# Four graph layers on one core: the two middle layers run as one pipeline, constants and first pairs a phase ahead

## What was changed

Phases 1 and 2, before two calls with a barrier between them, are one block of instructions. Between their loops stands a cycle that both share: stage B of layer 1 on the last pair alternates with stage A of layer 2 on the first pair, on every engine. The six places for split weights, most of a stage's buffers, its PSUM banks and the residual's places serve both layers; the residual takes 4 pair places of 8 in these phases, and four pair places hold layer 2's constants and the two stages' contexts. The first pair of phases 1, 2 and 3 is normalised at the end of the phase before, and each phase's constants are loaded in the phase before. The arithmetic of a pair is the same. Line prefixes are those of the diff, "..." marks what is cut.

```diff
+class GraphConstants(Constants):
+
+
+    BIASES = {1: ["l1_bl{}", "l1_br{}", "l1_bs{}"], 2: ["l2_b{}"]}
+
+    def __init__(self, core, kind, places, columns):
+        dram, names = core.dram, self.BIASES[kind]
+        n = len(names)
+        self.biases = [[places[:, n * j + i, :] for i in range(n)] for j in range(2)]
+        self.gamma, self.beta = places[:, 2 * n, :], places[:, 2 * n + 1, :]
+        self.gammaT, self.betaT = columns[:, 0, :], columns[:, 1, :]
+        copies = [(self.biases[j][i], dram[b.format(j)].partition_broadcast(P))
+                  for j in range(2) for i, b in enumerate(names)]
+        copies += [(self.gammaT, dram[f"l{kind}_gammaT"]), (self.betaT, dram[f"l{kind}_betaT"]),
+                   (self.gamma, dram[f"l{kind}_gamma"].partition_broadcast(P)),
+                   (self.beta, dram[f"l{kind}_beta"].partition_broadcast(P))]
+        super().__init__(core, kind, copies)
...
-    def finish(self, sp, store):
+    def finish(self, sp, store, is_last):
 
 
         pairs = self.core.pairs
-        ahead = self.core.x_ahead = bool(self.core.weights.next)
+        ahead = self.core.x_ahead = not is_last
...
                 if is_first:
+                    if isinstance(k, int) and k == NP - 1:
+                        norm.dve_moments(dve, NP, 0)
                     take_o(k, 1, place)
                     take_result(k, 0, spot(k, FIRST_OUT))
...
-            norm.dve_moments(dve, 0, 0)
-            core.weights.dve_low(dve, 0, 1)
+            if is_first:
+                norm.dve_moments(dve, 0, 0)
+                norm.dve_xhat(dve, 0)
+            splits.dve_low(dve, 0, 1)
             low_h(0)
-            core.weights.dve_low(dve, 1, 3)
+            splits.dve_low(dve, 1, 3)
             norm.dve_moments(dve, 1, 1)
...
+            if is_first:
+                norm.dve_xhat(dve, NP)
...
-            normalise(0)
-            core.weights.pool_low(pool)
+            pool.sem_inc(norm.centred.sem, G)
+            splits.pool_low(pool)
             constants.wait(pool)
             normalise(1)
...
+def graph_phases(nc, core):
+
+
 
     NP = core.pairs
-    bias_names = {1: ["l1_bl{}", "l1_br{}", "l1_bs{}"], 2: ["l2_b{}"]}[kind]
     with ExitStack() as ctx:
-        def sb(name, shape, dt=F32):
-            return ctx.enter_context(nc.sbuf_tensor(f"g{kind}_{name}", shape, dt))
-
-        biases = [[sb(b.format(j), [P, D]) for b in bias_names] for j in range(2)]
-        gammaT, betaT = sb("gammaT", [P, C]), sb("betaT", [P, C])
-        gamma, beta = sb("gamma", [P, D]), sb("beta", [P, D])
-        dram = core.dram
-        consts = [(biases[j][i][:, :], dram[b.format(j)].partition_broadcast(P))
-                  for j in range(2) for i, b in enumerate(bias_names)]
-        consts += [(gammaT[:, :], dram[f"l{kind}_gammaT"]), (betaT[:, :], dram[f"l{kind}_betaT"]),
-                   (gamma[:, :], dram[f"l{kind}_gamma"].partition_broadcast(P)),
-                   (beta[:, :], dram[f"l{kind}_beta"].partition_broadcast(P))]
-        constants = Constants(core, consts)
-        weights = core.weights.begin_phase(ctx, kind)
-        x = Residual(nc, core, dram["x_mid"], dram["x_mid"])
-        norm = InputNorm(nc, core, ctx, f"l{kind}", x)
-        A = Stage(nc, core, ctx, kind, 0, weights[:3], biases[0], norm)
-        B = Stage(nc, core, ctx, kind, 1, weights[3:], biases[1], norm)
-        A.source = (norm.xhat, norm.ready)
-        B.source = (A.t, A.t_ready)
-        B.x = x
-        B.gammaT, B.betaT, B.gamma, B.beta = gammaT, betaT, gamma, beta
+        parts = core.weights.places(ctx, [f"graph_weight{j}" for j in range(Weights.MOST)])
+        places = [StagePlaces(core, ctx, index) for index in range(2)]
+        sides, messages = [], []
+        for p in places:
+            with ExitStack() as inner:
+                sides.append(SidePlaces(core, inner, p.tag))
+            messages.append(MessagePlaces(core, ctx, p.tag))
+
+        def open_layer(kind, own):
+            constants = core.constants[kind]
+            splits = PhaseWeights(core, kind, parts)
+            x = Residual(nc, core, core.dram["x_mid"], core.dram["x_mid"], Residual.GRAPH_SLOTS)
+            norm = InputNorm(nc, core, x)
+            A = Stage(core, places[0], own[0], kind, parts[:3], constants.biases[0])
+            B = Stage(core, places[1], own[1], kind, parts[3:], constants.biases[1])
+            A.source = (norm.xhat, norm.ready)
+            B.source = (A.t, A.t_ready)
+            B.x = x
+            B.gammaT, B.betaT, B.gamma, B.beta = constants.gammaT, constants.betaT, constants.gamma, constants.beta
+            core.signals.end_phase()
+            return constants, splits, x, norm, A, B
+
+        constants1, splits1, x1, norm1, A1, B1 = open_layer(1, sides)
+        constants2, splits2, x2, norm2, A2, B2 = open_layer(2, messages)
...
+            A1.start_adj(sp, 0)
             core.signals.raise_fresh(sp)
-            x.start(sp, norm)
-            A.load_adj(sp, 0, 0)
-            constants.load(sp)
-            A.load_adj(sp, 1, 1)
+            x1.start(sp, norm1)
+            A1.start_adj(sp, 1)
             for k in range(2):
-                B.load_adj(sp, k, k)
-            core.weights.load_next(sp)
-
-            def store(k, parity):
+                B1.start_adj(sp, k)
+            splits1.load_next(sp)
+
+            for s in x1.stored:
+                sp.wait_ge(s.sem, s.base)
+            constants2.load(sp)
...
+            x2.load(sp, norm2, 0, 0)
+            store(B1, x1, NP - 3, 1)
+            x2.load(sp, norm2, 1, 1)
+            A1.all_used(sp)
+            for k in range(2):
+                A2.load_adj(sp, k, k)
+            store(B1, x1, NP - 2, 0)
+            x2.load(sp, norm2, 2, 0)
+            B1.all_used(sp)
+            for k in range(2):
+                B2.load_adj(sp, k, k)
+            splits2.load_next(sp)
+            core.constants[3].load(sp)
+            A2.load_adj(sp, 2, 0)
+            store(B1, x1, NP - 1, 1)
+            B2.load_adj(sp, 2, 0)
+            for k, parity in late_steps(sp, NP):
+                load(A2, B2, x2, norm2, k + 2, parity)
+                store(B2, x2, k - 1, 1 - parity)
+            x2.finish(sp, lambda k, parity: store(B2, x2, k, parity), False)
...
+            B1.pe_transpose_h(pe, NP - 1)
+            splits2.wait_split(pe, 1)
+            A2.pe_messages(pe, 0, 0, 0)
+            B1.pe_gram(pe, NP - 1)
+            A2.pe_messages(pe, 0, 0, 1)
+            B1.pe_linears(pe, NP - 1, 0, (0,))
+            splits2.wait_split(pe, 2)
+            A2.pe_messages(pe, 0, 1, 0)
+            B1.pe_linears(pe, NP - 1, 0, (1,))
+            A2.pe_messages(pe, 0, 1, 1)
+            B1.pe_linears(pe, NP - 1, 0, (2,))
+            splits2.wait_split(pe, 3)
+            A2.pe_linear(pe, 0, A2.weights[2], 0, 6)
+            B1.pe_linears(pe, NP - 1, 1, (0,))
+            B1.pe_transpose_delta(pe, NP - 1)
+            A2.pe_scores(pe, 0)
+            B1.pe_linears(pe, NP - 1, 1, (1, 2))
+            A2.pe_linear(pe, 0, A2.weights[2], 1, 7)
+            B1.pe_context(pe, NP - 1, 0)
+            A2.pe_context(pe, 0, 0)
+            B1.pe_context(pe, NP - 1, 1)
+            A2.pe_transpose_h(pe, 1)
+            A2.pe_context(pe, 0, 1)
+            A2.pe_messages(pe, 1, 0, 0)
+            splits2.wait_all_split(pe)
...
+            B1.act_h(act, NP - 1)
+            A1.all_used(act)
+            A2.act_messages(act, 0, 0, 0)
+            A2.act_messages(act, 0, 0, 1)
+            B1.act_exps(act, NP - 1)
+            norm2.act_rstd(act, 1)
+            A2.act_messages(act, 0, 1, 0)
+            A2.act_messages(act, 0, 1, 1)
+            B1.act_self(act, NP - 1, 0)
+            A2.act_exp_u(act, 0)
+            B1.act_self(act, NP - 1, 1)
+            splits2.act_high(act, 3, 5)
+            A2.act_h(act, 1)
+            splits2.act_high(act, 5, 6)
+            B1.act_rstd(act, NP - 1)
+            A2.act_rstd(act, 0)
+            A2.act_messages(act, 1, 0, 0)
+            constants2.wait(act)
+            B1.all_used(act)
...
+            splits1.dve_low(dve, 0, 2)
+            A1.dve_low_h(dve, 0)
+            A1.dve_shift(dve, 0)
+            norm1.dve_moments(dve, 1, 1)
+            splits1.dve_low(dve, 2, 3)
+            constants1.wait(dve)
+            A1.dve_side(dve, 0, 0, 0)
...
+            clear(A2)
+            splits2.dve_low(dve, 1, 2)
+            B1.dve_row_max(dve, NP - 1)
+            B1.dve_low_h(dve, NP - 1)
+            B1.dve_negate(dve, NP - 1)
+            norm2.dve_stats(dve, 1, 1)
+            splits2.dve_low(dve, 2, 3)
+            B1.dve_edges(dve, NP - 1, 1)
+            B1.dve_diagonal(dve, NP - 1)
+            B1.dve_side(dve, NP - 1, 0, 0)
+            norm2.dve_aggregate(dve, 1)
+            B1.dve_normalise(dve, NP - 2)
+            B1.dve_side(dve, NP - 1, 0, 1)
+            constants2.wait(dve)
+            norm2.dve_xhat(dve, 1)
+            A2.dve_lin(dve, 0, 0)
```

(210 more changed lines are left out.)

680 lines of the change are left out of this document (279 added, 401 removed).

## The computation

```python
# x: 64 x 128 x 384, adj: 64 x 128 x 128, float32
h = relu(layernorm(x)); x = x + L0(h, adj)   # attention, 12 heads, adjacency as bias, output projection
h = relu(layernorm(x)); x = x + L1(h, adj)   # two inner layers, in each:
#   u = h @ h.T / sqrt(D); a = softmax(u); d = a * adj; attn = d / (sum(d) + 1e-10)
#   ctx = triu(attn, 1) @ (h @ Wl.T + bl) + diag(attn) * (h @ Ws.T + bs) + tril(attn, -1) @ (h @ Wr.T + br)
#   h = relu(layernorm(ctx) * g + beta)
h = relu(layernorm(x)); x = x + L2(h, adj)   # two inner layers, in each:
#   u = h @ (h @ Wleft.T).T on and above the diagonal, h @ (h @ Wright.T).T below it, / sqrt(D)
#   d = exp(u) * adj; ctx = (d / (sum(d) + 1e-10)) @ (h @ Wlin.T + b)
#   h = relu((ctx - mean) / (std + 1e-3) * a + b)
h = relu(layernorm(x)); x = x + L3(h, adj)   # attention, 12 heads, masked by adj > 0
```

## Baseline

| | |
|---|---|
| time, median of 3 (lowest to highest) | 3196.47 us (3192.55 to 3198.09) |
| time of the profiled execution | 3191.79 us |
| span of the profiled execution | 3190.1 us |
| mean granted TensorE clock | 0.984 |

### One profiled run, no edit

The page is one execution under the profiler, slowest core; times in us unless marked ns, Lnnn a source line. Parts: engine busy times, 40 slices in busy tenths (PEclk is TensorE's granted clock), DMA queues, the critical chain, the costliest instruction groups (busy, mean ns, idle before and its releaser), DMA issues. The chain is left out here.

```text
span 3190.1 us, 81043 instructions
## 1 busy us (share of the span) xinstructions
PE 3049.2 (96%) x27200; PEld 2793.2 (88%) x27200; DVE 2432.1 (76%) x5044; ACT 1648.0 (52%) x5686; POOL 1074.6 (34%) x1103
## 2 busy tenths in 40 slices
PE   7999999996999999999996999999999969999998
PEld 6999999985999999999986999999999959999997
DVE  5888888874877887777875777777777757787876
ACT  5777777772333333323323333333333338888887
POOL 3333333322344444344342222222222223444443
PEclk9999999998999999999998999999999989999999
DMA  3111111103011111110112111111111111111110
GB/s 119 46 41 45 41 46 39 41 27 101 28 38 39 32 36 38 39 39 28 39 34 70 46 48 47 48 47 49 49 49 49 51 40 47 53 51 53 51 53 32
DMA packets 145231, 149.22 MB, mean 47 GB/s; under 512 B 9744, under 2 KB 142736, under 8 KB 145168
## 3 DMA queue, kind: packets, MB, share of 16 engines
q1 hardware_dynamic: 145168, 148.42, 15.1%
HBM read 98.05 MB, written 50.33 MB: 47 GB/s over the span
## 5 line engine op out<-in xcount | busy, mean ns | idle before, releaser
L773 ACT ACTIVATE l_probs<-l_s,l_s_shift 128x128 f32<-128x128 f32 x1536 | 593.7, 397 | 8.1 <-DVE l_s_shift L922 7.9
L780 ACT ACTIVATE l_probsT<-l_back 128x512 f32<-128x512 f32 x384 | 216.5, 599 | 171.8 <-PE l_back L617 171.8
L773 ACT ACTIVATION_READ_ACCUMULATOR l_probs<-l_s,l_s_shift 128x1 f32 x1536 | 301.8, 196 | 0.0
L913 DVE TENSOR_TENSOR l_s<-l_SO,l_bias 128x1536 f32<-128x1536 f32 x128 | 224.7, 1756 | 50.0 <-PE l_SO L608 37.6
L1686 POOL TENSOR_SCALAR l_second_t<-l_second_t 128x768 f32<-128x768 f32 x62 | 172.6, 2784 | 240.6 <-DVE l_second_t L1636 240.6
L918 DVE TENSOR_REDUCE l_s_max<-l_s 128x12 f32<-128x1536 f32 x128 | 223.2, 1743 | 2.3
L617 PE MATMUL l_back<-ident,l_probs 128*128 128x128 f32 x1536 | 211.8, 274 | 6.9 <-ACT l_probsT L780 4.5
L617 PEld LDWEIGHTS l_back<-ident,l_probs 128*128 128x128 f32 x1536 | 178.9, 141 | 15.5 <-issue 7.2
L111 PE MATMUL l_front<-l_hT_hi,l_wq_hi 128*128 128x256 f32 x576 | 177.3, 308 | 3.6 <-DVE l_hT_lo L892 3.6
L111 PE MATMUL l_front<-l_hT_hi,l_wk_hi 128*128 128x256 f32 x576 | 170.5, 296 | 0.0
L112 PE MATMUL l_front<-l_hT_lo,l_wq_hi 128*128 128x256 f32 x576 | 163.9, 284 | 0.0
(11 more groups left out here) (282 smaller groups left out, 10800.1 us busy)
## 6 DMA issues: line engine op xcount, KB each, us to landing
x_mid<-x SPq DMA_DIRECT2D x96, 384.0 KB, 2.5
x<-x_mid SPq DMA_DIRECT2D x96, 384.0 KB, 3.3
x<-in_x SPq DMA_DIRECT2D x32, 384.0 KB, 3.3
out<-x SPq DMA_DIRECT2D x32, 384.0 KB, 2.5
l_adj<-in_adj SPq DMA_DIRECT2D x64, 128.0 KB, 2.9
l_first_adj<-in_adj SPq DMA_DIRECT2D x64, 128.0 KB, 2.4
l_second_adj<-in_adj SPq DMA_DIRECT2D x64, 128.0 KB, 2.1
l_first_adjT<-in_adjT SPq DMA_DIRECT2D x32, 128.0 KB, 2.5
```

The lines of the kernel that those rows point to most:

```text
L773: ins = nc.scalar.activation(probs[:, g, r, c, :], s[:, g, r, c, :], ACT.Exp, bias=s_shift[:, g, r, c:c + 1], accum_out=s_sum[:, g, c, r:r ...
L780: nc.scalar.activation(probsT[:, g, c].rearrange("p r k -> p (r k)"), back[slot][:, :], ACT.Copy).then_inc(back_free[slot].sem, 1)
L913: nc.vector.tensor_tensor(s[:, g], S, b[:, None, None, :].to_broadcast([P, R, C, P]), ALU.add).then_inc(s_taken.sem, 1)
```

## Timing with the edit

New time over old: 0.9853, so faster.

| | before | after |
|---|---|---|
| time, median (lowest to highest) | 3195.23 us (3192.55 to 3198.09) | 3148.74 us (3144.43 to 3151.02) |
| span of the profiled execution | 3190.1 us | 3145.1 us |
| mean granted TensorE clock | 0.984 | 0.990 |

The ratio is 0.9853, with a 95% interval of 0.9836 to 0.9870: 46.5 us less. The medians are of four executions of each kernel; the 3196.47 us ahead of the prediction is the median of the first three of the kernel before.

A forecast was written before the change was run, and what follows sets the result against it. TensorE was taken to bound the middle phases' loops, so only phase changes could win: 26 us (middle) + 12 (start of phase 1) + 4 (start of phase 3) = 42 us, 3196.5 - 42 = 3154 us, range 3139 to 3171 us.

The forecast's parts named there:

- Only the changes of phase gain: Whole kernel: TensorE bounds the middle phases' loops, so the change can win only where the phases meet.
- the change leaves that work as it is: Loops of the middle phases: TensorE's work there, busy all the time at full clock, stays unchanged.
- The middle, 26 us: Between phases 1 and 2: last B and first A, 63.6 us in sequence, become a common cycle of about 37 us, saving 26.
- VectorE will hold the common cycle: Between phases 1 and 2: VectorE's 34.1 us of work exceeds TensorE's 30, so it holds the cycle at about 37 us.
- The wait of 11.25 us and the filling of waits: Between phases 1 and 2: 11.25 us before the first transpose go, and each stage's matmuls fill the other's waits.
- The start of phase 1, 12 us: Start of phase 1: VectorE's 10.04 us and TensorE's 4.63 us waits are both on the path; 12 of 14.7 us saved.
- The start of phase 3, 4 us: Start of phase 3: of TensorE's 13.83 us wait, mostly the last pair's own end, 4 us are saved; weight splitting takes over.
- The way to the other side: Middle cycles: 4 residual places for 8 delay some 60 cycles by 0.8 us each, giving 3202 us; held unlikely, slower 0.02.

## Looking back

### Why the prediction was right, and where its reasons were not

The forecast was 3154 us, 42 us less than before; 3148.74 us was measured, 46.5 us less. **The main cause is the change of phase in the middle.** From stage B's context matmuls on the last pair of the first loop to stage B's first work in phase 2 the time fell from 67.7 to 39.0 us, by 28.75 of the 45.0 us that the two profiled executions differ. TensorE's idle time in it went from 27.1 to 3.9 us. Its busy time went from 40.7 to 35.1 us, most of that because the granted clock over the stretch rose from 0.80 to 0.96. Taking the change back in steps divides the 28.75 us: 10.8 us come from the alternation of the last B with the first A (run one after the other, the stretch took 49.8 us), 9.2 us from the first pair's normalisation, transposes and copies done before B has ended (taken back as well: 59.0 us), 0.8 us from splitting three weights early (59.8 us), and 7.9 us from the missing barrier together with the work and the loads that had stood in order around it. These shares hold for this order of steps; another order may divide the sum otherwise.

Point by point:

- **Only the changes of phase gain.** This was right for what the change does to the work, but the loops did move: the cycle of phase 1 got shorter by 0.21 us and that of phase 2 longer by 0.21 us, over all 5.9 us less and 6.5 us more. The step "the change leaves that work as it is" left this out, and the sum held because the two cancel, which is luck. With the same instructions and other buffer places the cycles were 28.48 and 26.79 us (28.40 and 26.98 after the change). So the places alone can move phase 2's cycle by 0.19 us, about what it moved, and phase 1's by 0.08 us; that the whole of the 0.21 us in phase 1 comes from places is not shown.
- **The middle, 26 us.** Up to the same matmul as in the forecast (63.6 us before), 38.2 us were measured where 37 were forecast, 25.4 us less. Another 3 us fell right behind it, where stage B had waited 2.94 us for stage A's result.
- **"VectorE will hold the common cycle."** This step failed. The forecast set VectorE's 34.1 us of work against about 30 us of TensorE's. In the 38.2 us VectorE was busy for 26.1 us and TensorE for 34.0 us (at a mean granted clock of 0.96), with no wait longer than 2.1 us. TensorE holds the shared cycle, if not quite without a gap as in the loops, and the right length came from the wrong engine; VectorE's term was 8 us too large and TensorE's 4 us too small, and that the sum still came near is luck again. Counting an engine's busy time over the old stretch brought in work that the new kernel does elsewhere: the first pair's normalisation and one of the splits (3.5 us) went into the cycle before, and the last steps of stage B's last pair (3.8 us) went behind the stretch, its addition to the residual to GpSimd.
- **The wait of 11.25 us and the filling of waits.** Both went as forecast. The forecast gave no split between them; the alternation alone is 10.8 of 28.75 us. With the stages in turn, nothing done ahead and no barrier the wait for the first pair was still 4.57 us; the other 6.7 us had been stage B's last pair, which VectorE finished first, the barrier, and the clearing of buffers.
- **The start of phase 1, 12 us.** Measured 10.9 us. The forecast held that two waits were on the path, VectorE's 10.04 us for the last constant and TensorE's 4.63 us for the first normalised pair, and took 12 of their 14.7 us. The first was, in full: with the constants' load put back alone, the start took 48.4 us, 10.8 us longer and as long as before the change (48.6 us), and the kernel took 3156.95 us. The second was not on the path before the change, as VectorE stood for the constants long after the transposes: this step failed. The pair's normalisation counts only once the constants are early, and then little: with it put back alone, the start took 1.8 us longer. Of the 4.63 us, 2.28 us remain in the changed kernel, where the first transposes wait for SyncE. The next wait in line is much as it was: TensorE stands for 7.95 us (7.01 before) until VectorE has emptied a PSUM buffer, and VectorE is late because instructions of less than 0.3 us take 2.4 to 2.7 us while GpSimd splits three weights.

VectorE's and GpSimd's timelines of the kernel after, at that place:

```profile
738.51 0.29 DVE L1618 SCALAR_TENSOR_TENSOR first_delta<-first_e,first_adj 128x128 f32<-128x128 f32 x1
...
738.72 2.73 DVE L1618 SCALAR_TENSOR_TENSOR first_delta<-first_e,first_adj 128x128 f32<-128x128 f32 x1
```

```profile
738.50 8.11 POOL L200 TENSOR_TENSOR graph_weight_lo<-weight_raw,graph_weight_hi 128x1152 fp32r<-128x1152 f32 x3 [14.89 <-ACT graph_weight_hi L185]
```

The same operation takes 0.29 us and then 2.73 us, as long as one of GpSimd's three. The Trainium skill, page "SBUF — State Buffer", section "SBUF: two separate sides", says that a VectorE operation with two SBUF inputs and a GpSimd operation that reads SBUF hold one port pair by an exclusive lock for the whole instruction; the trace agrees, with these 2.73 us against 0.29 us. No run moves the splits away from there, so what they cost the start is not shown.

- **The start of phase 3, 4 us.** Measured 3.7 us. The wait of the first transposes fell from 13.83 to 8.01 us, by more than was gained; the 8.01 us are the last pair's own end and the barrier. Behind the transposes the wait for the first pair's low parts grew from 1.36 to 2.18 us, beside the weight splits, as forecast. Ahead of them 1.3 us were lost, as VectorE takes the next pair's statistics before stage B's low parts (a wait of 6.38 us against 5.09).
- **Not in the sum.** Phase 0 got 2.1 us shorter: its first pair is normalised by VectorE and no longer by GpSimd, and the first transposes start at 11.93 us and not at 15.79 us. Phase 0 varies by 2.7 us from trace to trace, but all seven traces with this start have it shorter than the one trace before.
- **The way to the other side.** A residual with 4 places in place of 8 delays nothing: TensorE is busy for all of 750 and 720 us in the two loops after the change. The 0.8 us a cycle at which such a delay was priced show in no run.

What stays open: how the 7.9 us divide between the barrier, stage B's last pair finished ahead of the next first one, and the constants and adjacencies loaded behind the barrier, beyond what the timelines let one read; and which buffer it is whose place matters, and why. Neither was tried.

### What to carry to other kernels

Where one engine is busy all the time in the loops, look at the seams between phases. What that engine idles there, and what its slower clock adds, is what a common cycle can win: here TensorE idled for 27.1 of 67.7 us, and 28.75 us were won. A bit over a third of it was alternation, the rest the next phase's first item taken ahead and the barrier dropped. Count the other engines' work by what stands in the new cycle, not by their busy time in the old stretch. A late constant cost its whole wait here, and its load a phase earlier left no trace in that phase (725.0 us without it, 724.6 to 727.3 us with it). Of two waits side by side only the one that ends last pays. After such a change, compare the length of an inner cycle before and after to a hundredth of a microsecond: buffer places alone took 0.2 us off a cycle of 27 us, and two shifts of 0.2 us cancelled in the total here.

### What the hardware showed that was not expected

The pitch of back-to-back matmuls depends on where buffers lie in SBUF, with no wait in the profile and the clock at 2.4 GHz. Moving six weight buffers behind the stages' buffers, and so the stages' buffers forward, with the same instructions in the same order, changed the cycle of phase 1 from 28.40 to 28.48 us and that of phase 2 from 26.98 to 26.79 us; the second is 0.7% of the phase. Six traces with the first layout agree on 28.40 and 26.98 us; the second layout has one trace. The Trainium skill says in the page "SBUF — State Buffer", section "SBUF: two separate sides", that on the engines' side only the port pair shared by VectorE and GpSimd causes contention, and that TensorE's ports never wait on anyone. The runs do not say whether what they show is contention or something in TensorE's own reads, but a layout is not neutral for it: 6934 matmuls against 7006 in the same 720 us.
